# Copies and evictions of the first attention stage: VectorE or ScalarE, in an attention and feed-forward block on eight cores

## What was changed

Four kinds of copy or eviction in stage A go from VectorE to ScalarE: the cast of the chunk of x into `xa_bf` (L381, main chunks), the eviction of q and k with their bias (L406), the eviction of v (L443), and the copy of the transposed features (L460). The functions are `Copy` and `Identity`. The waits on these go over to ScalarE's semaphore. Nothing else is touched.

```diff
             else:
-                V_((lambda v, ci=ci: v.tensor_copy(
+                A_((lambda a, ci=ci: a.activation(
                     ap3(xa_bf),
-                    AP(x_sb, ci * 256, [[DB * NOWN, 128], [NOWN, 8], [1, 256]]))),
-                   waits=[("din", n_din0)])
-                fw = []
+                    AP(x_sb, ci * 256, [[DB * NOWN, 128], [NOWN, 8], [1, 256]]),
+                    AF.Copy)), waits=[("din", n_din0)])
+                fw = [("ac", P.snap("ac"))]
...
                 for jj in range(4):
-                    V_((lambda v, dst=dst, dstoff=dstoff, jj=jj, jb0=jb0:
-                        v.tensor_scalar(
+                    A_((lambda a, dst=dst, dstoff=dstoff, jj=jj, jb0=jb0:
+                        a.activation(
                             dst[:, dstoff + jj * 256:dstoff + (jj + 1) * 256],
-                            psA[:, jj * 256:(jj + 1) * 256],
-                            bqkv_sb[:, jb0 + jj:jb0 + jj + 1], None, op0=ALU.add)),
+                            psA[:, jj * 256:(jj + 1) * 256], AF.Identity,
+                            bias=bqkv_sb[:, jb0 + jj:jb0 + jj + 1])),
                        waits=[("pe", pp)] if jj == 0 else [])
-                return P.snap("dv")
+                return P.snap("ac")
...
-                V_((lambda v, sub=sub, vab=vab: v.tensor_copy(
+                A_((lambda a, sub=sub, vab=vab: a.activation(
                     AP(vab, sub * 1056, [[2 * 1056, 128], [66, 16], [1, 64]]),
-                    AP(psA, 0, [[1024, 128], [64, 16], [1, 64]]))),
+                    AP(psA, 0, [[1024, 128], [64, 16], [1, 64]]), AF.Copy)),
                    waits=[("pe", pv)])
-                free = P.snap("dv")
+                free = [("ac", P.snap("ac"))]
...
-            V_((lambda v, kTb=kTb: v.tensor_copy(kTb[:, :], psT[:, :])),
+            A_((lambda a, kTb=kTb: a.activation(kTb[:, :], psT[:, :], AF.Copy)),
                waits=[("pe", pt)])
-            marks[ci] = dict(kfT_done=P.snap("dv"))
+            marks[ci] = dict(kfT_done_ac=P.snap("ac"))
...
-                   waits=[("dv", slot_dv[sl]), ("dv", kfT_done)])
+                   waits=[("dv", slot_dv[sl]), ("ac", kfT_done_ac)])
```

More of the change, by code:

```diff
@@ L390, in stageA_gen, with qkv_pass @@
             yield
-            def qkv_pass(jb0, dst, dstoff, first_dv):
+            def qkv_pass(jb0, dst, dstoff, first_w):
                 for jj in range(4):
@@ L400, in qkv_pass @@
                             start=(db == 0), stop=(db == DB - 1))),
-                           waits=[("dv", first_dv), ("dw", n_dw0)]
+                           waits=list(first_w) + [("dw", n_dw0)]
                            if (jj == 0 and db == 0) else [])
@@ L404, in qkv_pass @@
                 for jj in range(4):
-                    V_((lambda v, dst=dst, dstoff=dstoff, jj=jj, jb0=jb0:
-                        v.tensor_scalar(
+                    A_((lambda a, dst=dst, dstoff=dstoff, jj=jj, jb0=jb0:
+                        a.activation(
                             dst[:, dstoff + jj * 256:dstoff + (jj + 1) * 256],
-                            psA[:, jj * 256:(jj + 1) * 256],
-                            bqkv_sb[:, jb0 + jj:jb0 + jj + 1], None, op0=ALU.add)),
+                            psA[:, jj * 256:(jj + 1) * 256], AF.Identity,
+                            bias=bqkv_sb[:, jb0 + jj:jb0 + jj + 1])),
                        waits=[("pe", pp)] if jj == 0 else [])
-                return P.snap("dv")
-            free = ln_done
+                return P.snap("ac")
+            free = [("dv", ln_done)]
             if not carry:
                 for pp_ in range(2):
-                    free = qkv_pass(pp_ * 4, qk_bf, pp_ * 1024, free)
+                    free = [("ac", qkv_pass(pp_ * 4, qk_bf, pp_ * 1024, free))]
                     yield
-                free = emit_features(qk_bf, qfb, False)
+                free = [("dv", emit_features(qk_bf, qfb, False))]
                 yield
             for pp_ in range(2):
-                free = qkv_pass(8 + pp_ * 4, qk_bf, pp_ * 1024, free)
+                free = [("ac", qkv_pass(8 + pp_ * 4, qk_bf, pp_ * 1024, free))]
                 yield
-            free = emit_features(qk_bf, kfb, carry)
+            free = [("dv", emit_features(qk_bf, kfb, carry))]
             kf_done = P.snap("dv")
@@ L434, in stageA_gen @@
                             start=(db == 0), stop=False)),
-                           waits=[("dv", free)] if (db == 0 and oh == 0) else [])
+                           waits=list(free) if (db == 0 and oh == 0) else [])
                 for oh in range(2):
@@ L477, in stageA_gen @@
                                 start=(sub == 0), stop=(sub == 1), **kw)),
-                           waits=[("dv", marks[ci]["kfT_done"])]
+                           waits=[("ac", marks[ci]["kfT_done_ac"])]
                            if (hh == 0 and sub == 0) else [])
@@ L494, in emit_stageB @@
             qfb, kfb, kTb, vab = qf2[parity], kf2[parity], kT2[parity], va2[parity]
-            kfT_done = marks[ci]["kfT_done"]
+            kfT_done_ac = marks[ci]["kfT_done_ac"]
             V_((lambda v: v.tensor_copy(
```

## What the kernel has to compute

```python
x = x + layernorm(attn(layernorm(x)))
x = x + layernorm(ffn(layernorm(x)))

def attn(x):                                  # 16 heads of 64, per batch row
    q, k, v = split(x @ w_qkv.T + b_qkv)
    qf, kf = features(q), features(k)         # of z/|z| and omega: proj**2 * exp(proj*s - n)
    kv_cum = cumsum(kf[:, None] * v) ; k_cum = cumsum(kf)      # causal, over tokens
    out = (qf . kv_cum) / max(qf . k_cum, 1e-6)
    return out @ w_out.T + b_out

def ffn(x):                                   # 64 rails of 16, 4 heads, times 4
    h = gelu(einsum(einsum(rails(x), rail_maker), rail_up_proj))
    return h @ w_cproj.T                      # 16384 -> 1024
```

## The kernel as it stood

| quantity | before |
|---|---|
| time, median of 2 runs | 4376.16 us (4347.4 and 4404.91) |
| profiled execution: time, span of the slowest core | 4342.94 us, 4341.4 us |
| spans of the 8 cores | 4310.9 to 4341.4 us |
| PE busy | 2226.0 us (51%) |
| DVE busy | 1063.7 us (25%) |
| ACT busy | 775.2 us (18%) |
| chain that ended last | PE 45%, DVE 23%, DMA 11%, ACT 10%, issue 7% |
| granted TensorE clock, cores of the dies | 0.705 and 0.710 |

### Its profile

One profiled execution on the slowest core, in us unless ns is written; L12 is line 12 of the kernel. 1 busy time (PEld: TensorE's weight loads), 2 busy tenths in 40 slices (PEclk: granted clock), 3 DMA queues, 4 the chain that ended last, 5 costly groups with the idle time before them and its releaser, 6 DMA issues.

```text
span 4341.4 us, 30271 instructions; the slowest of 8 cores (4310.9 to 4341.4 us)
## 1 busy us (share of the span) xinstructions
PE 2226.0 (51%) x10253; PEld 1012.7 (23%) x10368; DVE 1063.7 (25%) x1774; ACT 775.2 (18%) x1065; POOL 51.4 (1%) x73
## 2 busy tenths in 40 slices
PE   0343434535444444534444766666664666666665
PEld 0222212222222222322221222222222222222222
DVE  0333333333333333333335100000003200000003
ACT  0111211221221122121210311111111311111111
POOL 1000000000000000000000000000000000000000
PEclk9666666656656565656655788888887788888887
DMA  8000000000000000000002022222223022222221
GB/s 164 5 5 10 5 10 0 1 0 1 1 0 0 1 1 0 1 0 0 1 0 45 1 39 39 39 39 39 39 39 78 1 39 39 39 39 39 39 39 39
DMA packets 55076, 99.55 MB, mean 23 GB/s; under 512 B 2368, under 2 KB 18880, under 8 KB 53824
## 3 DMA queue, kind: packets, MB, share of 16 engines
q0 software_dynamic: 44880, 80.82, 11.9%
q1 hardware_dynamic: 10048, 16.79, 1.2%
HBM read 170.03 MB, written 8.39 MB: 41 GB/s over the span
## 4 chain that ended last, share of the span: by engine, by line
PE 45%; DVE 23%; DMA 11%; ACT 10%; issue 7%; DVEq 2%; ACTq 1%; POOL 0%; SPq 0%; POOLq 0%
PE psB L803 23%; DMA wc<-wcT 9%; PE psA L396 6%; PE psA L766 3%; DVE oacc L821 3%; DVE qk_bf L406 2%; PE psA L429 2%; DVE railsM L528 2%; DMA xa_bf<-x_carry 2%; PE psB L601 1%; DVE f32s L319 1%; DVE pn_bf L346 1%; PE psA L272 1%; DVEq L83 1%; PE psA L339 1%
## 5 line engine op out<-in xcount | busy, mean ns | idle before, releaser
L803 PE MATMUL psB<-hsl,wc 128*128 128x512 bf16 x4004 | 1036.2, 402 | 572.1 <-DMA wc<-wcT 444.5
L803 PEld LDWEIGHTS psB<-hsl,wc 128*128 128x128 bf16 x4096 | 374.7, 101 | 1104.2 <-issue 776.9
L777 ACT ACTIVATE hsl<-psA 128x512 bf16<-128x512 f32 x512 | 306.0, 598 | 1351.0 <-PE psA L766 1348.8
L821 DVE TENSOR_TENSOR oacc<-oacc,psB 128x2048 f32<-128x2048 f32 x56 | 128.1, 2287 | 1441.9 <-PE psB L803 1441.9
L396 PE MATMUL psA<-ln_bf,wqkv_bf 128*128 128x256 bf16 x1536 | 249.6, 341 | 85.1 <-DVEq L83 85.1
L266 PE MATMUL psA<-xa_bf,allones_bf 128*128 128x256 bf16 x256 | 58.9, 409 | 379.2 <-DMA xa_bf<-x_carry 216.5
L766 PE MATMUL psA<-ln,railsM 32*128 32x512 bf16 x512 | 207.4, 407 | 24.3 <-DVEq L83 13.6
L396 PEld LDWEIGHTS psA<-ln_bf,wqkv_bf 128*128 128x128 bf16 x1536 | 183.9, 122 | 145.9 <-issue 91.1
L579 ACT ACTIVATE f32sB<-f32sB 64x256 f32<-64x256 f32 x128 | 53.2, 416 | 774.0 <-DVEq L83 774.0
L429 PE MATMUL psA<-wqkv_bf,ln_bf 128*128 128x512 bf16 x489 | 157.0, 492 | 40.6 <-DVEq L83 37.9
L262 ACT ACTIVATE sq_bf<-xa_bf 128x2048 bf16<-128x2048 bf16 x32 | 61.2, 1911 | 553.8 <-DVEq L83 300.4
(11 more groups left out here) (150 smaller groups left out, 2049.6 us busy)
## 6 DMA issues: line engine op xcount, KB each, us to landing
wc<-wcT POOLq DMA_DIRECT2D x32, 2048.0 KB, 17.9
x_sb<-x_own SPq DMA_DIRECT2D x8, 1024.0 KB, 24.2
y_out<-oacc SPq DMA_DIRECT2D x8, 1024.0 KB, 4.4
wqkv_bf<-wqkvT POOLq DMA_DIRECT2D x8, 768.0 KB, 49.5
xa_bf<-x_carry POOLq DMA_DIRECT2D x8, 512.0 KB, 5.9
wout_bf<-woutT POOLq DMA_DIRECT2D x8, 256.0 KB, 68.9
rut_bf<-rut POOLq DMA_DIRECT2D x4, 128.0 KB, 5.7
omega_bf<-omega POOLq DMA_DIRECT2D x2, 128.0 KB, 16.4
```

The lines of the kernel that those rows point to most:

```text
L777: A_((lambda a, fcl=fcl, zsl=zsl, hb=hb: a.activation(hb[:, fcl * 512:(fcl + 1) * 512], psA[:, zsl * 512:(zsl + 1) * 512], AF.Gelu)), wait ...
L803: t.matmul(psB[:, ob * 512:(ob + 1) * 512], wcbufs[fcl // 8][:, (fcl % 8) * 1024 + obi * 128: (fcl % 8) * 1024 + (obi + 1) * 128], hb[:, f ...
L821: V_((lambda v, g=g, obg=obg: v.tensor_tensor(AP(oacc, obg * 4096 + g * 512, [[8 * 1024, 128], [1024, 4], [1, 512]]), AP(oacc, obg * 4096 ...
```

## Timing with the edit

Change in run time: -2.1%.

The kernel takes 4251.39 us (median of 11 runs) where the kernel before takes 4350.82 us (median of 10); the ratio is 0.9788, with a 95% interval of 0.9753 to 0.9823. Of 4343 us that is 92 us (77 to 107). The interval reaches across 0.98, so whether the gain is above 2% stays open. Ratios and intervals leave out executions in which one die ran at a lower clock; the medians do not.

A forecast was written before the change was run, and what follows sets the result against it. The prediction took no engine as the attention part's bound, but an in-order chain hopping PE, VectorE, ScalarE. Savings of 11.8 us for each of seven overlapped chunks, 83 us, took the profiled 4343 us to 4260 us, within 4236 to 4290.

The forecast's parts named there:

- Four passes: Main chunks: four projection evictions no longer hold VectorE before the mask product; saves 2.0 us a pass, 8.0 us a chunk.
- The second eviction of v: Main chunks: it sits behind the output evictions in VectorE's queue; moving it saves 1.4 us with its gap.
- The transpose copy and the cast of x: Main chunks: 1.23 us each plus gaps on VectorE; on ScalarE both end by 1396, before needed; saves 2.4 us.
- The sum: All savings in main chunks together: 11.8 us for each of seven overlapped chunks, 83 us in the kernel.
- The carry chunks: Nothing overlaps there; cheaper evictions and a dearer transpose copy change under 0.5 us a chunk, counted as nothing.
- The way to the other side: Copy and Identity force ScalarE table changes, 1.3 us each, some 12 a chunk: about 250 us more; slower had chance 0.03.

The follow-up runs named there:

- the six kernels: Before, after, projections alone, other three alone, after with idle work back, before with evictions behind mask: 1280.2, 1197.5, 1219.1, 1241.7, 1238.5, 1242.1 us, first to last L301.
- The two halves of the change: Against the kernel before: only q and k evictions moved to ScalarE, ratio 0.9852; only cast of x, v eviction and transpose copy moved, 4302.01 us.

## Review

### Why the prediction was right

The forecast was 4260 us, within 4236 to 4290 us, a gain of 83 us; the measured median is 4251.39 us, and the gain 92 us (ratio 0.9788, 0.9753 to 0.9823). The forecast gave 0.52 to a gain of over 2%; the interval does not decide that.

**The cause.** The gain comes from VectorE's queue, as the prediction said. In the main chunks, instructions of the next chunk's stage A stood ahead of the mask product L528 of the running head (VectorE's product of the scores with the causal mask), although its operands had been there for 2.33 us. With the change L528 starts 0.38 us after the end of a projection pass instead of 2.60 us. From the first main chunk's residual add to the last one's the time fell by 82.7 us (1280.2 to 1197.5), and by 61.1 us with the evictions of q and k moved alone. With four useless VectorE instructions put back at their old place in the changed kernel, which held L528 for 1.70 us more, it went back up by 41.0 us, where 1.70 us x 4 passes x 6 chunks gives 40.8. With the evictions on VectorE as before, only queued behind L528, it fell by 38.1 us without any work moved off the engine. ScalarE is hardly the better evictor: 474 ns against 484 ns for one, and in the carry chunks, where no head's work stands in the queue, the period stayed at 78.5 us.

**Four passes, forecast 2.0 us each.** The step was: four evictions no longer hold the mask product, which then waits only for its score matmuls. Right in mechanism, a little low: 2.22 us each. The wait that is left is 0.38 us where about 0.5 was estimated, and 0.11 us between the end of the pass and the first eviction, which the forecast did not count, went too.

**The second eviction of v, forecast 1.4 us.** The stretch from the last mask product to the residual add fell from 32.12 to 30.15 us, 1.97 us, and not only by the eviction. Its other part is a term that the forecast lacked, eight matmuls of the layernorm (L272). They are in the chains of before and after (start us, us, what):

```profile
1386.81 1.88 PE psB L272 x8
```

```profile
1338.52 1.05 PE psB L272 x8
```

PE's granted clock was 0.50 of 2.4 GHz in the first stretch and 1.00 in the second. In the kernel before it was 0.50 at this place in all seven overlapped chunks; after, it was 1.00 in four and 0.63 to 0.65 in three. The eviction itself gave 1.1 us in five chunks and 1.5 us in two (6.32 or 6.67 us before, 5.21 after, from the first output eviction to the layernorm's squares).

**The transpose copy and the cast of x, forecast 2.4 us.** 2.15 us (5.92 to 3.77 us from the residual add to the first mask product). They are slower on ScalarE (1.88 and 1.91 us against 1.23) and end under the residual add anyway, as the forecast had it.

**The sum.** 11.8 us forecast for an overlapped chunk, 13.5 us measured (194.5 to 181.0 us): four waits give 8.9 us and the two other stretches 4.1 us; the rest is a balance that no term held, the passes themselves 1.0 us slower and the heads behind them 1.4 us faster. That 83 us were forecast and 82.7 us lie between the first and the last residual add is chance: that stretch holds six overlapped chunks (80.9 us less) and the last chunk alone (1.9 us less). The first overlapped chunk lost 10.2 us and the stage A ahead of it 7.5 us. Together that is 100.4 us in the profiled executions, so the sum was some 17 us low; the forecast range was wide enough for that.

**A term left out.** The first main chunk's stage A, which runs by itself after the carry chunks, was counted nowhere. The time from the last carry chunk's state update to the first mask product fell from 112.5 to 105.0 us. 1.06 us of it is the cast of x, which no longer waits for the 32 small state updates on VectorE, 1.05 us the copy and the cast at the end of the stage, 1.7 us one v pass that took 3.61 us instead of 5.30 us (granted clock 1.00 against 0.68), 1.4 us one k pass of 5.06 instead of 6.42 us (0.71 against 0.56). The rest was not taken apart.

**The carry chunks, forecast nothing.** Right: 78.47 and 78.63 us between two state updates. The transpose copy there costs 0.65 us more (1.88 against 1.23 us). By their durations the other moved instructions give back about 0.6 us: two evictions of v (1.02 against 1.23 us each) and two groups of four projection evictions (2.20 against 2.30 us each). One size in that sum was off: an eviction with its bias takes 0.474 us on ScalarE, not 0.42 us. The Trainium skill ("ScalarE: Activation LUTs", section "What ACT_TABLE_LOAD costs") gives about 280 ns plus 0.833 ns per column for an instruction with a pointer bias, by estimate 493 ns for 256 columns; the trace has 474 ns.

**The way to the other side, table loads.** The forecast's rival was that `Copy` and `Identity` make ScalarE change its function table, at some 250 us in all. It did not come. The groups of the trace that load a table are the same in the kernel after as before, 5 loads in all, none at the moved lines:

```profile
L777 ACT ACT_TABLE_LOAD x2 | 2.6, 1283 | 8.8 <-PE psA L766 8.8
L287 ACT ACT_TABLE_LOAD x2 | 2.6, 1283 | 8.3 <-DVEq L83 8.3
L201 ACT ACT_TABLE_LOAD x1 | 1.3, 1283 | 57.8 <-DVEq L83 57.8
```

The same page of the Trainium skill, section "Table sets: the hidden batching unit", says that cheap functions such as copy and identity are in every set; this trace agrees, with 0 loads for the 248 moved instructions. The prediction said that no row shows the price of a load; the trace of the kernel before does show it, 1283 ns.

### What to carry to other kernels

Where two stages share in-order queues, ask of each eviction what stands behind it in its queue, not how busy its engine is: 2.4 us of VectorE work on an engine that was 25% busy cost 2.2 us each time, since a head's instruction stood behind it whose operands were ready. Moving such work to an engine that idles at that moment pays even where it is slower there (1.9 against 1.23 us for the two copies), as long as it ends before it is needed. A stage that runs the same code without a neighbour is a free control: if its period stays (78.5 us a carry chunk here), the other engine's own speed was not the reason for a gain elsewhere.

### What was not expected of the hardware

The time of a pass of 32 matmuls is not fixed. In the overlapped chunks of the six kernels (28 passes each) it lies between 4.5 and 6.1 us with instructions of the same shapes, and it goes with the clock that PE was granted: the length of a pass times its granted share of 2.4 GHz is 3.59 to 3.63 us for every one of the 168. Stretches of the kernel before that hold its four passes of one chunk: us, PE busy (matmuls), granted clock as a share of 2.4 GHz, DMA share, GB/s.

```profile
1428.00:1433.00 5.00, 5.00 (x38) 0.78 0.00 0
1442.00:1449.00 7.00, 6.79 (x39) 0.62 0.00 1
1493.00:1500.00 7.00, 6.96 (x39) 0.61 0.00 0
1509.00:1515.00 6.00, 5.90 (x40) 0.74 0.01 3
```

The short passes (4.5 and 4.7 us) have 0.78 and 0.74, the long ones (about 5.9 us) 0.62 and 0.61, between the two levels of 1.2 and 2.4 GHz (0.50 and 1.00). Each pass follows stretches in which PE waits for the chain of a head, and how much of a pass ran at the lower level differed from run to run of the table with what stood before it. The four passes of one chunk of the changed kernel have 0.61 to 0.66:

```profile
1376.00:1382.00 6.00, 6.00 (x38) 0.66 0.01 3
1389.00:1395.00 6.00, 6.00 (x36) 0.61 0.00 0
1437.00:1443.00 6.00, 6.00 (x36) 0.62 0.00 0
1450.00:1457.00 7.00, 6.74 (x39) 0.63 0.01 2
```

So savings of one or two us in such a chunk are not additive. The two halves of the change saved 61.1 and 38.5 us alone and 82.7 us together, and each half alone had shorter passes (21.58 and 19.95 us for four) than the two together (22.19 us). The heads behind the passes got 1.2 to 1.4 us a chunk faster with either half, and no more than 1.4 with both. That the granted clock sets the length of a pass is read from the traces; what moves the clock from one kernel to the next stays open, and no run held the clock while the rest changed.

The other is a price: the same VectorE instruction (a bias added to 128x256 float32, written as bfloat16) took 0.353 us with its operand in SBUF and 0.484 us with its operand in PSUM.
